# Routed attention: two of four heads selected by GpSimd, and VectorE's maximum put right behind its reciprocal

## The chip, the cores and the metric

The kernel runs on one core of a Trainium2 chip. The metric is the device time of one execution in microseconds. Five engines work side by side, each in the order of its own instructions, and wait for one another through semaphores: TensorE (PE in the profile), VectorE (DVE), ScalarE (ACT), GpSimd (POOL) and SyncE (SP), which issues transfers.

## The reference

The program takes 64 samples of 36 image tokens and 77 text tokens, T = 113 tokens of width 256, through four layers: a state-space mixer, routed attention, grouped attention and routed experts. The change lies in routed attention. It has 16 heads of width 64, and each sample uses the four that its router scored highest, scaled by a gate g:

```python
dist = softmax(mean(x @ Wr + br, axis=1))
top_vals, top_idx = top_k(dist, 4)
Qk = take_along_axis(Q, idx, axis=1) * g      # Q = x @ Wq + bq, Kk and Vk likewise
scores = einsum('bksd,bktd->bkst', Qk, Kk) / sqrt(64)
attn = softmax(scores, axis=-1)
out = einsum('bkst,bktd->bksd', attn, Vk)     # then @ Wo + bo, added to h
```

## The kernel before, in words

The phases run one after another. In the routed phase a first part normalises and transposes all samples into `r_xnt`, a second part (`route`, L979) finds for every sample the four heads (`heads`) and their gates (`picks`), and a third (`routed_attention`, L1056) computes the attention, one sample a step. Only this third part changes.

Rather than projecting all 16 heads, it copies for each sample the q, k and v weights of its four heads, each times its gate, into `wsel` (two buffers) and their biases into `bsel` (eight slots), and projects with those. The head's number is read from `heads` into a register of the copying engine (`value_load`), and the copy's source address is computed from it.

The order of work is written out by hand. `in_steps` (L773) runs a list of pairs of a lag and a function on each engine: in step i the function works on sample i minus its lag. The lags are SEL 0, QKV 1, SC 2, EX 3, TR 4, O 5, OUT 6. The first 8 steps are written out, then a hardware loop makes seven turns of 8 steps, and six steps empty the pipeline. In step i, with s for the sample of each function, each engine does in this order:

- GpSimd: copies the current x of sample i into `xcur` (L1124); multiplies the exponentials of i-3 by the reciprocal sums (L1129); adds the output bias to h of i-5 (L1135).
- ScalarE: four exponentials with their sums for i-3 (L1152); copies the attention output of i-5 with its bias to SBUF (L1166); the transposed weights of i-4 (L1159); v of i-1 (L1144).
- VectorE: the reciprocal of the sums of i-3 (L1205); the residual of i-6 (L1211); select for sample i, four heads, each a register load, a product of 128x384 for the weights (L1180) and one of 64x3 for the biases (L1183); the row maximum of the scores of i-2 and its negative, scaled (L1197, L1200); q and k of i-1 with their bias to SBUF (L1192).
- PE: output of i-6 (L1265); weighted v of i-5 (L1257); the turn of the weights of i-4 (L1248); scores of i-2 (L1240); projection of i-1, q and k first (L1226), then v (L1232).
- SyncE: stores h of i-7 and loads h of i-2.

There is one buffer for the scores (`psc`). So the scores of a sample wait until the exponentials of the sample before it have read it (`wait(pe, a_ex, s)`), and its maximum waits for the scores. PE's projection waits for x (`g_x`) and the selection (`d_sel`). The selection of sample s waits until the projection of s-2 has read the weight buffer (`t_qkv`) and until ScalarE has used the bias slot of s-8 (`a_ot`).

Of the kernel before, what the change touches and what calls it, by code (L numbers as in the profile page):

```python
# [8 lines left out]
ALU = mybir.AluOpType  # L9
# [7 lines left out]
P = 128  # L17
# [6 lines left out]
KD = D // P  # L24
# [748 lines left out]
def in_steps(eng, stages, items, lead, unroll=4, base=0):  # L773


    tail = max(lag for lag, _ in stages)

    def step(i, t):
        for lag, work in stages:
            if not isinstance(i, int) or 0 <= i - lag < items:  # L780
                work(i + (base - lag), (t - lag) % unroll)

    for i in range(lead):
        step(i, i % unroll)
    with eng.Fori(0, (items - lead) // unroll) as m:
        for t in range(unroll):
            step(unroll * m + (lead + t), t)
    for i in range(items, items + tail):
        step(i, i % unroll)


def wait(eng, sem, value):

    if not isinstance(value, int) or value > 0:
        eng.wait_ge(sem, value)
# [117 lines left out]
HEADS = 16  # L913
ACTIVE = 4
DH = 64
# [3 lines left out]
def routed_phase(nc, io, idf, h_in, h_out):  # L919

    with ExitStack() as ctx:
# [52 lines left out]
        with ExitStack() as inner:  # L974
            n = Memory(nc, inner, "ra_")
            routed_attention(nc, n, inner, idf, xnt, wqkv, bcol, wo, bo, picks, heads, h_in, h_out)
# [79 lines left out]
def routed_attention(nc, m, ctx, idf, xnt, wqkv, bcol, wo, bo, picks, heads, h_in, h_out):  # L1056
    A = ACTIVE
    UNROLL = 8
    wsel = [m.sb(f"wsel{b}", [P, KD, 3, A, DH]) for b in (0, 1)]
    bsel = m.sb("bsel", [P, UNROLL, 3, KD])  # L1060
# [10 lines left out]
    h = [m.sb(f"h{b}", [P, D]) for b in range(UNROLL)]  # L1071
# [6 lines left out]

    g_x = m.sem("g_x")
    d_sel = m.sem("d_sel")  # L1080
    t_qkv = m.sem("t_qkv")
    d_qk = m.sem("d_qk")
    a_v = m.sem("a_v")
# [9 lines left out]
    a_ot = m.sem("a_ot")  # L1093
# [5 lines left out]
    N = SAMPLES  # L1099
    SEL, QKV, SC, EX, TR, O, OUT = range(7)  # L1100
    LEAD = 8
# [18 lines left out]
    @block.gpsimd  # L1120
    def _(pool):
        def current(s, t):
            wait(pool, t_qkv, (s - 1) * 2)
            pool.tensor_copy(xcur[t % 2][:], xnt[:, :, bass.ds(s * T, T)]).then_inc(g_x, 1)  # L1124

        def normal(s, t):
            pool.wait_ge(d_rec, s + 1)
            tile = pr[t % 2][0:T, :, :]
            pool.tensor_tensor(tile, tile, rec[t % 2][0:T, :].unsqueeze(2).to_broadcast([T, A, T]), ALU.mult)\  # L1129
                .then_inc(g_pn, 1)  # L1130

        def out_bias(s, t):
            pool.wait_ge(loaded[t], 32 * (s // UNROLL + 1) if isinstance(s, int) else (s - t) * 4 + 32)
            tile = h[t][0:T, :]
            pool.tensor_tensor(tile, tile, bo[0:T, :], ALU.add).then_inc(g_bo, 1)  # L1135

        in_steps(pool, [(SEL, current), (EX, normal), (O, out_bias)], N, LEAD, UNROLL)

    @block.scalar
    def _(act):  # L1140
# [31 lines left out]
    @block.vector  # L1172
    def _(dve):
        def select(s, t):
            wait(dve, t_qkv, (s - 1) * 2)
            wait(dve, a_ot, s - 7)
            for a in range(A):
                rows = slice(DH * (a % 2), DH * (a % 2) + DH)
                head = dve.value_load(heads[0:1, bass.ds(s, 1), a:a + 1].rearrange("p s a -> p (s a)"), min_val=0, max_val=HEADS - 1)
                dve.tensor_scalar(wsel[t % 2][:, :, :, a, :],  # L1180
                                  wqkv[:, :, bass.ds(head, 1), :].rearrange("p k h (x d) -> p k (h x) d", x=3),
                                  picks[:, bass.ds(s, 1), a:a + 1].rearrange("p s a -> p (s a)"), None, ALU.mult)
                ins = dve.tensor_scalar(bsel[rows, t, :, a // 2],  # L1183
                                        bcol[rows, bass.ds(head, 1), :].rearrange("p h x -> p (h x)"),
                                        picks[rows, bass.ds(s, 1), a:a + 1].rearrange("p s a -> p (s a)"), None, ALU.mult)
            ins.then_inc(d_sel, 1)

        def biased(s, t):
            dve.wait_ge(t_qkv, s * 2 + 1)
            wait(dve, t_sc, s - 1)  # L1190
            bias = bsel[:, t, 0:2, :].rearrange("p x k -> p (x k)")
            dve.tensor_tensor(qk[t % 2][:], pqk[t % 2][:, 0:C].rearrange("p (c t) -> p c t", c=4),  # L1192
                              bias.unsqueeze(2).to_broadcast([P, 4, T]), ALU.add).then_inc(d_qk, 1)

        def highest(s, t):
            dve.wait_ge(t_sc, s + 1)
            dve.tensor_reduce(top[0:T, :].rearrange("p (x y) -> p x y", x=2), scored, AX_X, ALU.max).then_inc(d_mx, 1)  # L1197
            dve.wait_ge(d_mx, s + 1)
            wait(dve, a_ex, s - 1)
            dve.tensor_scalar(neg[t % 2][0:T, :], top[0:T, :], -DH ** -0.5, None, ALU.mult).then_inc(d_neg, 1)  # L1200

        def inverse(s, t):
            dve.wait_ge(a_ex, s + 1)
            wait(dve, g_pn, s - 1)
            dve.reciprocal(rec[t % 2][0:T, :], tot[t % 2][0:T, :]).then_inc(d_rec, 1)  # L1205

        def residual(s, t):
            dve.wait_ge(g_bo, s + 1)
            dve.wait_ge(t_out, s + 1)
            tile = h[t][0:T, :]  # L1210
            dve.tensor_tensor(tile, tile, pout[0:T, 0:D], ALU.add).then_inc(d_h, 1)  # L1211

        in_steps(dve, [(EX, inverse), (OUT, residual), (SEL, select), (SC, highest), (QKV, biased)], N, LEAD, UNROLL)

    @block.tensor
    def _(pe):
        def project(s, t):
            w = wsel[t % 2]
            x = xcur[t % 2]
            pe.wait_ge(g_x, s + 1)  # L1220
            pe.wait_ge(d_sel, s + 1)
            wait(pe, d_qk, s - 1)
            for c in range(4):
                part = w[:, :, c // 2, 2 * (c % 2):2 * (c % 2) + 2, :].rearrange("p k a d -> p k (a d)")
                for k in range(KD):
                    ins = pe.matmul(pqk[t % 2][:, c * T:(c + 1) * T], part[:, k, :], x[:, k, :],  # L1226
                                    start=(k == 0), stop=(k == KD - 1))
            ins.then_inc(t_qkv, 1)
            wait(pe, a_v, s)
            part = w[:, :, 2, :, :].rearrange("p k a d -> p k (a d)")  # L1230
            for k in range(KD):
                ins = pe.matmul(pv[0:T, 0:D], x[:, k, :], part[:, k, :], start=(k == 0), stop=(k == KD - 1))  # L1232
            ins.then_inc(t_qkv, 1)

        def scores(s, t):
            pe.wait_ge(d_qk, s + 1)
            wait(pe, a_ex, s)
            for a in range(A):
                rows = slice(DH * (a % 2), DH * (a % 2) + DH)
                ins = pe.matmul(scored[:, a % 2, a // 2, :], qk[t % 2][rows, a // 2, :], qk[t % 2][rows, 2 + a // 2, :],  # L1240
                                start=True, stop=True)
            ins.then_inc(t_sc, 1)

        def turn_weights(s, t):
            pe.wait_ge(g_pn, s + 1)
            wait(pe, a_tr, s)
            for a in range(A):
                ins = pe.transpose(ptr[0:T, a * T:(a + 1) * T], pr[t % 2][0:T, a, :], idf[0:T, 0:T])  # L1248
            ins.then_inc(t_tr, 1)

        def weighted(s, t):
            pe.wait_ge(a_tr, s + 1)
            pe.wait_ge(a_v, s + 1)
            wait(pe, a_ot, s)
            for a in range(A):
                at = (a // 2) * T
                ins = pe.matmul(po[DH * (a % 2):DH * (a % 2) + DH, at:at + T], v[t % 4][0:T, a, :], prt[t % 2][0:T, a, :],  # L1257
                                start=True, stop=True)
            ins.then_inc(t_o, 1)

        def output(s, t):
            pe.wait_ge(a_ot, s + 1)
            wait(pe, d_h, s)
            for k in range(KD):
                ins = pe.matmul(pout[0:T, 0:D], ot[t % 2][:, k, :], wo[:, k, :], start=(k == 0), stop=(k == KD - 1))  # L1265
            ins.then_inc(t_out, 1)

        in_steps(pe, [(OUT, output), (O, weighted), (TR, turn_weights), (SC, scores), (QKV, project)], N, LEAD, UNROLL)


# [964 lines left out]
```

## Time and profile before

| | us |
|---|---|
| median of three runs | 4591.37 (4586.84 to 4593.23) |
| profiled execution | 4583.86 |
| span of its profile | 4582.1 |
| routed attention, from the first copy of x to the last residual | 2212.6 to 2720.0 |

The span is the time between the first and the last instruction of one profiled execution; the execution's own time is 1.8 us longer. Busy times are those in which an engine executes; a wait is put down to what ended it. Instructions are given with their line number, the tile written and the tiles read. PEclk or granted clock is the share of TensorE's full clock.

### The profile page before, as it was taken

The page shows a single profiled execution, that of the slowest core. Times are in us where ns is not written, and L with a number is a line of the kernel's source. Part 1 is how long each engine was busy: PE and PEld are TensorE (multiplying, and loading weights), DVE is VectorE, ACT ScalarE, POOL GpSimd, SP SyncE. Part 2 cuts the span into 40 slices and gives each one's busy share as a digit, 9 for nine tenths or more (in the row PEclk, how much of TensorE's full clock was granted, in tenths as well). Part 3 has the DMA queues.
Part 4 walks back from the last instruction along what each step waited for, and adds up shares of the span by engine and source line. Part 5 has one row for each costly group of instructions (what it writes and reads, how often), then busy time and mean ns, then how long its engine had stood idle before and what let it go on. Part 6 is the DMA issues. An engine that isn't in the chain of part 4 may idle for free. (4 is left out here: it accounts for less than half of the span.)

```text
span 4582.1 us, 58665 instructions
## 1 busy us (share of the span) xinstructions
PE 3674.0 (80%) x17806; PEld 2248.7 (49%) x17806; DVE 2992.7 (65%) x3876; ACT 1973.0 (43%) x3772; POOL 2418.8 (53%) x1778
## 2 busy tenths in 40 slices
PE   4788878877777888766788865999999995498990
PEld 2344434433333444335666653666666664366660
DVE  2988998989988899895566665666665655200112
ACT  4666666666666666641233331333333342221210
POOL 4777777777777777772222223444444432730225
PEclk8999999989989999996788876999999996599995
DMA  2000000000000000003011022000000002442656
GB/s 68 14 22 22 22 22 19 11 22 22 18 18 22 22 22 13 9 8 97 22 29 31 29 62 57 20 27 23 27 23 27 24 29 62 150 165 94 177 143 147
DMA packets 167141, 211.06 MB, mean 46 GB/s; under 512 B 15472, under 2 KB 151344, under 8 KB 166640
## 3 DMA queue, kind: packets, MB, share of 16 engines
q1 hardware_dynamic: 153424, 171.00, 12.3%
q0 software_dynamic: 12288, 33.57, 3.0%
q10 hardware_dynamic: 1184, 3.58, 0.2%
q8 instruction: 109, 1.79, 0.2%
q14 instruction: 136, 1.11, 0.1%
HBM read 137.52 MB, written 70.58 MB: 45 GB/s over the span
## 5 line engine op out<-in xcount | busy, mean ns | idle before, releaser
L340 POOL TENSOR_TENSOR m_dbu<-m_du,m_bs 128x904 f32<-128x904 f32 x512 | 1080.0, 2120 | 281.7 <-DVE m_hs L552 274.7
L552 DVE TENSOR_TENSOR_SCAN m_hs<-m_da,m_dbu 128x904 f32<-128x904 f32 x512 | 1041.8, 2035 | 78.6 <-ACT m_da L484 62.1
L674 PE MATMUL m_py<-m_hs,idf 128*128 128x452 f32 x2048 | 949.4, 589 | 1.2 <-DVE m_hs L565 1.2
L484 ACT ACTIVATE m_da<-m_delta,m_nega 128x448 f32<-128x448 f32 x1024 | 604.9, 627 | 206.2 <-DVE m_hs L552 195.3
L565 DVE TENSOR_TENSOR m_hs<-m_hs,m_pc 128x904 f32<-128x904 f32 x512 | 560.9, 1095 | 66.7 <-PE m_pc L665 51.8
L674 PEld LDWEIGHTS m_py<-m_hs,idf 128*128 128x128 f32 x2048 | 421.6, 207 | 261.8 <-issue 240.4
L1447 POOL TENSOR_TENSOR ga_pr<-ga_pr,ga_rec 113x1808 f32<-113x1808 f32 x64 | 205.5, 3211 | 558.2 <-DVE ga_rec L1522 558.2
L665 PE MATMUL m_pc<-m_bc,m_sel 96*128 96x452 bf16 x512 | 195.2, 381 | 264.5 <-DVE m_hs L565 264.4
L2100 DVE COPY ex_ans<-ex_pd 128x512 f32<-128x512 f32 x32 | 22.1, 692 | 461.0 <-PE ex_pd L2153 461.0
L1518 DVE TENSOR_REDUCE ga_tot<-ga_pr 113x16 f32<-113x1808 f32 x64 | 130.3, 2036 | 295.3 <-ACT ga_pr L1463 295.3
L1470 ACT ACTIVATE ga_prt<-ga_ptr 113x452 f32<-113x452 f32 x256 | 140.1, 547 | 328.4 <-PE ga_ptr L1600 324.3
L665 PEld LDWEIGHTS m_pc<-m_bc,m_sel 96*128 96x128 bf16 x512 | 50.3, 98 | 437.5 <-DVE m_hs L565 418.3
L473 ACT ACTIVATE m_bs<-m_pp 128x452 f32<-128x452 f32 x256 | 139.6, 545 | 239.9 <-PE m_pp L661 239.9
L1621 PE MATMUL ga_px<-ga_wo,ga_ot 128*113 128x256 f32 x1024 | 236.5, 384 | 0.6 <-ACT ga_ot L1477 0.6
L2142 PE MATMUL ex_pu<-ex_xt,e_wi 128*128 128x512 f32 x512 | 227.5, 603 | 2.3 <-ACT ex_xt L2083 2.3
L2153 PE MATMUL ex_pd<-e_wo,ex_hid 128*128 128x256 f32 x1024 | 225.0, 380 | 1.4 <-ACT ex_hid L2088 1.4
L630 PE MATMUL m_pp<-m_xnt,m_w 128*128 128x452 f32 x512 | 218.1, 548 | 5.8 <-ACT m_upad L405 2.9
L2088 ACT ACTIVATE ex_hid<-ex_pu 128x512 f32<-128x512 f32 x128 | 76.4, 597 | 337.1 <-PE ex_pu L2142 337.1
L1542 PE MATMUL ga_px<-g_xnt,ga_wq 128*128 (+1 forms) x512 | 211.6, 557 | 12.3 <-DVE ga_qm L1494 7.5
L661 PE MATMUL m_pp<-m_bc,m_sel 96*128 96x452 bf16 x256 | 103.7, 405 | 137.1 <-ACT m_bs L473 68.4
L1180 DVE TENSOR_SCALAR ra_wsel<-r_wqkv,r_picks 128x384 f32 x256 | 137.4, 537 | 108.8 <-issue 71.8
L2153 PEld LDWEIGHTS ex_pd<-e_wo,ex_hid 128*128 128x128 f32 x1024 | 193.2, 190 | 30.0 <-ACT ex_hid L2088 3.0
(264 smaller groups left out, 6805.1 us busy)
## 6 DMA issues: line engine op xcount, KB each, us to landing
e_wi<-in_ewi SPq DMA_DIRECT2D x16, 1024.0 KB, 5.1
e_wo<-in_ewo SPq DMA_DIRECT2D x16, 1024.0 KB, 7.7
m_patches<-in_patches SPq DMA_DIRECT2D x16, 768.0 KB, 5.8
places<-ga_zero SPq DMA_DIRECT2D x64, 128.0 KB, 1.7
ex_tok<-places SPq DMA_DIRECT2D x16, 512.0 KB, 8.8
answers<-ex_ans SPq DMA_DIRECT2D x16, 512.0 KB, 9.4
h<-m_fresh SPq DMA_DIRECT2D x16, 448.0 KB
m_h<-h SPq DMA_DIRECT2D x16, 448.0 KB
```

The source lines that it names most:

```text
L340: pool.tensor_tensor(dbu[i % 4][:], du[b][:, 2 * jp:2 * jp + 2].rearrange("p j s t -> p j (s t)"), bs[:, n, :].unsqueeze(1).to_broadcast([ ...
L484: ins = act.activation(da[i % 2][:, j * C:(j + 1) * C].rearrange("p (s t) -> p s t", s=QUAD)[:, :, 1:T], delta[b][:, 2 * jp + j, :, 1:T], ...
L552: dve.tensor_tensor_scan(cell[:].rearrange("p j c -> p (j c)"), da[i % 2][:, 0:2 * C], dbu[i % 4][:].rearrange("p j c -> p (j c)"), 0.0, A ...
L565: dve.tensor_tensor(cell[:], cell[:], pc[:, 0:C].unsqueeze(1).to_broadcast([P, 2, C]), ALU.mult)\
L630: ins = pe.matmul(pp[:, 0:C], weight[:, k, j * P:(j + 1) * P], xnt[:, k, :], start=(k == 0), stop=(k == KD - 1))
L665: pe.matmul(pc[:, 0:C], sel[:, NS + i % NS, :], bc[b][:], start=True, stop=True).then_inc(t_c, 1)
L674: ins = pe.matmul(py[:, j, 0:C], idf[:, :], hs[i % 4][:, j, :], start=(n == 0), stop=(n == NS - 1))
L1447: pool.tensor_tensor(tile, tile, rec[0:T, :].unsqueeze(2).to_broadcast([T, KV * REP, T]), ALU.mult)\
L1542: ins = pe.matmul(px[:, a, 0:C], w[:, k, a, :], xnt[:, k, cols], start=(k == 0), stop=(k == KD - 1))
L1621: ins = pe.matmul(px[0:T, 1, 0:D], ot[t % 2][:, x, r, :], wo[:, x, r, :], start=(x == 0 and r == 0), stop=(x == 1 and r == REP - 1))
L2142: ins = pe.matmul(pu[f % 2][:], wi[b][:, k, f * P:(f + 1) * P], xt[b][:, k, :], start=(k == 0), stop=(k == KD - 1))
L2153: ins = pe.matmul(pd[r][:, g % 2, :], hid[b][:, f, g * P:(g + 1) * P], wo[b][:, f, :], start=(f == 0), stop=(f == FT - 1))
```

## The change

Three edits, all in `routed_attention`:

- VectorE's `select` handles heads 0 and 1 only.
- GpSimd gets a `select` for heads 2 and 3, with `tensor_tensor` and a broadcast gate. It loads both head numbers into registers first, then issues the two weight products, waits for them, issues the two bias products and waits for those. GpSimd's order in a step becomes: normalisation of i-3, current x of i, select of i, output bias of i-5. The copy of x stood before the normalisation until now. PE's projection waits for the two new semaphores as well.
- VectorE's order in a step becomes reciprocal of i-3, maximum and negative of i-2, residual of i-6, select of i, bias of i-1. The maximum stood behind select until now.

```diff
+    g_wsel = m.sem("g_wsel")
+    g_sel = m.sem("g_sel")
...
-        in_steps(pool, [(SEL, current), (EX, normal), (O, out_bias)], N, LEAD, UNROLL)
+        def select(s, t):
+            wait(pool, t_qkv, (s - 1) * 2)
+            wait(pool, a_ot, s - 7)
+            found = [pool.value_load(heads[0:1, bass.ds(s, 1), a:a + 1].rearrange("p s a -> p (s a)"), min_val=0,
+                                     max_val=HEADS - 1) for a in (2, 3)]
+            for a in (2, 3):
+                gate = picks[:, bass.ds(s, 1), a:a + 1]
+                pool.tensor_tensor(wsel[t % 2][:, :, :, a, :],
+                                   wqkv[:, :, bass.ds(found[a - 2], 1), :].rearrange("p k h (x d) -> p k (h x) d", x=3),
+                                   gate.unsqueeze(3).to_broadcast([P, KD, 3, DH]), ALU.mult).then_inc(g_wsel, 1)
+            pool.wait_ge(g_wsel, s * 2 + 2)
+            for a in (2, 3):
+                rows = slice(DH * (a % 2), DH * (a % 2) + DH)
+                pool.tensor_tensor(bsel[rows, t, :, a // 2],
+                                   bcol[rows, bass.ds(found[a - 2], 1), :].rearrange("p h x -> p (h x)"),
+                                   picks[rows, bass.ds(s, 1), a:a + 1].rearrange("p s a -> p (s a)").to_broadcast([DH, 3]),
+                                   ALU.mult).then_inc(g_sel, 1)
+            pool.wait_ge(g_sel, s * 2 + 2)
+
+        in_steps(pool, [(EX, normal), (SEL, current), (SEL, select), (O, out_bias)], N, LEAD, UNROLL)
...
-            for a in range(A):
+            for a in (0, 1):
...
-        in_steps(dve, [(EX, inverse), (OUT, residual), (SEL, select), (SC, highest), (QKV, biased)], N, LEAD, UNROLL)
+        in_steps(dve, [(EX, inverse), (SC, highest), (OUT, residual), (SEL, select), (QKV, biased)], N, LEAD, UNROLL)
...
+            pe.wait_ge(g_wsel, s * 2 + 2)
+            pe.wait_ge(g_sel, s * 2 + 2)
```

## Rows read from the trace of the kernel before

**Rows 1.** The page, its first part: busy time of each engine, share, instructions.

```profile
PE 3674.0 (80%) x17806; PEld 2248.7 (49%) x17806; DVE 2992.7 (65%) x3876; ACT 1973.0 (43%) x3772; POOL 2418.8 (53%) x1778
```

**Rows 2.** Stretches: length, each engine's busy time, granted clock, DMA share, GB/s.

```profile
2257.00:2704.00 447.00, 363.10 (x2507) 302.12 (x2508) 277.72 (x740) 157.16 (x684) 113.72 (x170) 0.87 0.11 30
2900.00:3000.00 100.00, 100.00 (x804) 64.11 (x803) 62.26 (x67) 33.96 (x59) 42.32 (x30) 1.00 0.09 26
```

**Rows 3.** Groups by line, same stretch: count, busy us, mean ns, idle.

```profile
L1129 POOL TENSOR_TENSOR ra_pr<-ra_pr,ra_rec 113x452 f32<-113x452 f32 x57 | 53.7, 941 | 183.4 <-DVE ra_rec L1205 183.4
...
L1135 POOL TENSOR_TENSOR ra_h<-ra_h,r_bo 113x256 f32<-113x256 f32 x57 | 41.5, 729 | 0.0
...
L1197 DVE TENSOR_REDUCE ra_top<-ra_psc 113x4 f32<-113x452 f32 x57 | 35.8, 628 | 1.8
...
L1124 POOL COPY ra_xcur<-r_xnt 128x226 f32 x56 | 21.0, 375 | 146.1 <-PE ra_pv L1232 146.1
```

**Rows 4.** Waits, same stretch: waiter, waited for, total us, times, longest.

```profile
ACT ra_pr L1152 <- DVE ra_neg L1200: 82.7, 50, 3.3
...
DVE ra_rec L1205 <- ACT ra_pr L1152: 52.6, 53, 2.5
```

**Rows 5.** Timeline of VectorE: start us, us, instruction, idle before it.

```profile
2499.19 0.18 DVE L1205 RECIPROCAL ra_rec<-ra_tot 113x4 f32<-113x4 f32 x1 [0.90 <-ACT ra_pr L1152]
...
2500.34 0.94 DVE L1180 TENSOR_SCALAR ra_wsel<-r_wqkv,r_picks 128x384 f32 x1 [0.66 <-ACT ra_ot L1166]
...
2503.57 0.42 DVE L1180 TENSOR_SCALAR ra_wsel<-r_wqkv,r_picks 128x384 f32 x1 [0.48 <-issue]
...
2504.26 0.63 DVE L1197 TENSOR_REDUCE ra_top<-ra_psc 113x4 f32<-113x452 f32 x1
2504.93 0.17 DVE L1200 TENSOR_SCALAR ra_neg<-ra_top 113x4 f32<-113x4 f32 x1
...
2506.62 0.18 DVE L1205 RECIPROCAL ra_rec<-ra_tot 113x4 f32<-113x4 f32 x1 [0.90 <-ACT ra_pr L1152]
...
2516.13 0.18 DVE L1205 RECIPROCAL ra_rec<-ra_tot 113x4 f32<-113x4 f32 x1 [2.46 <-issue]
```

**Rows 6.** Timeline of TensorE: two steps.

```profile
2499.88 2.83 PE L1226 MATMUL ra_pqk<-ra_xcur,ra_wsel 128*128 128x113 f32 x16
2502.51 1.91 PE L1232 MATMUL ra_pv<-ra_wsel,ra_xcur 128*113 128x256 f32 x4
...
2506.73 0.65 PE L1240 MATMUL ra_psc<-ra_qk 64*113 64x113 f32 x8 [0.30 <-ACT ra_pr L1152]
2507.32 2.04 PE L1226 MATMUL ra_pqk<-ra_xcur,ra_wsel 128*128 128x113 f32 x16
2509.19 1.03 PE L1232 MATMUL ra_pv<-ra_wsel,ra_xcur 128*113 128x256 f32 x4
...
2511.55 0.65 PE L1248 MATMUL ra_ptr<-idf,ra_pr 113*113 113x113 f32 x4
```

**Rows 7.** Timeline of ScalarE: first exponential and the copy of v.

```profile
2505.13 0.36 ACT L1152 ACTIVATE ra_pr<-ra_psc,ra_neg 113x113 f32<-113x113 f32 x1 [0.29 <-DVE ra_neg L1200]
...
2510.26 0.38 ACT L1144 ACTIVATE ra_v<-ra_pv 113x256 f32<-113x256 f32 x1 [2.74 <-PE ra_pv L1232]
```

**Rows 8.** GpSimd: timeline, then single lines with ns min/median/max, first, last start.

```profile
2500.35 0.73 POOL L1135 TENSOR_TENSOR ra_h<-ra_h,r_bo 113x256 f32<-113x256 f32 x1
...
L305 POOL TENSOR_TENSOR m_rstd<-m_mv,m_half x16: 192/203/221, 29.4 to 1804.1; 113x4 f32<-113x4 f32 x16
...
L1438 POOL TENSOR_TENSOR ga_turned_q<-ga_qm x64: 1132/1146/1159, 2808.8 to 3722.8; 128x452 f32<-128x452 f32 x64
...
L1447 POOL TENSOR_TENSOR ga_pr<-ga_pr,ga_rec x64: 3208/3211/3213, 2856.4 to 3791.1; 113x1808 f32<-113x1808 f32 x64
```

**Rows 9.** Single lines of select on VectorE, same columns.

```profile
L1180 DVE TENSOR_SCALAR ra_wsel<-r_wqkv,r_picks x256: 402/420/955, 2213.6 to 2700.4; 128x384 f32 x128
...
L1179 DVEq TENSOR_LOAD <-r_heads x256: 297/305/559, 2212.6 to 2699.6; - x128
```

## The prediction

> **What bounds the kernel now.** The page comes first, to find how much of the span the changed stage holds. TensorE is busy 80% of the span and VectorE 65% [rows 1], but those are averages over four phases. The chain of waits on the page belongs to the expert phase at the end, so it says nothing of this change. The table of stretches and the groups by line are next: the stretch 2257 to 2704 us is nearly all loop of the routed attention. It shows 57 maxima (L1197) in 447 us, 7.84 us a sample, with PE 363, DVE 278, ACT 157 and POOL 114 us busy and a granted clock of 0.87 [rows 2, 3]. No engine is full: PE is busy 81%, so a ring of waits sets the step.
>
> The table of waits names the ring. ScalarE's exponentials wait 82.7 us in 50 cases for VectorE's negated maximum, and VectorE's reciprocal waits 52.6 us in 53 cases for the exponentials [rows 4]. The timelines give it in order. In the step from 2499.19 to 2506.62, VectorE does the reciprocal at 2499.19, the residual, four heads of select (first weight product at 2500.34, last at 2503.57), the maximum at 2504.26 and its negative at 2504.93. Only then can the exponentials begin (2505.13), and VectorE idles 0.90 us until their end lets the next reciprocal start at 2506.62 [rows 5, 7]. So the step is reciprocal to maximum 5.07, maximum to exponential 0.87, exponential to reciprocal 1.49: 7.43 us, with everything in series. Select is 3.92 us of it (2500.34 to 2504.26), with 1.15 us of reciprocal, residual and register work in front of its first product. The stretch's mean is longer, for one because of the loop's branch: the reciprocal at 2516.13 comes behind 2.46 us idle with "issue" as the reason [rows 5], where a step has 0.90 otherwise. The loop has seven such turns of 8 samples.
>
> **The change, part by part: the order of VectorE.** With the maximum right behind the reciprocal, the negative of sample s-2 is ready before residual, select and bias. Select then lies beside ScalarE's and PE's work and is no longer in front of the exponentials. What is late next has to be found among three rings.
>
> Ring one runs over ScalarE and PE. The maximum needs the scores; the scores need the single score buffer, freed by the exponentials of the sample before; and the exponentials stand in ScalarE's queue behind the copy of v, which needs PE's last product of the step. At full clock: exponentials to reciprocal 1.49, to the scores' first product 0.11 (2506.62 to 2506.73), scores to qk product 0.59, qk to v product 1.87, v product to ScalarE's copy 1.07 (2509.19 to 2510.26), the copy 0.38 [rows 6, 7]. Sum 5.51 us. PE's own work is nearly as long: 4.82 us from the scores (2506.73) to the turn (2511.55), and 0.65 for the turn, 5.47 us [rows 6]. At the lower clock level the same products of qk take 2.83 us and not 2.04, those of v 1.91 and not 1.03: 1.67 more [rows 6]. A granted 0.87 is 26% of the time at 1.2 GHz; with less PE idle in front of it I take 0.92, between this and the 1.00 of the grouped stage, where PE is busy throughout [rows 2]: 16%, so 0.27 us a step. The bounds are 0 and 0.43 (26%). Ring one: 5.8 us.
>
> Ring two is VectorE. Reciprocal to maximum is now the scores (0.11 + 0.65) and a wake of 0.04, 0.80; maximum to negative 0.67; negative to first weight product 1.23 (0.17, and the 1.15 above less the 0.09 that the reciprocal takes to be issued); from that to the second 1.08 (the mean of the three from 2500.34 to 2503.57); the last head's rest 0.69 (2503.57 to 2504.26); bias 0.63, of the same 452 columns as the maximum's 0.63 [rows 5]. Sum 5.10 us without waiting for GpSimd.
>
> **What moves to GpSimd.** Per sample: two weight products of 128x384, two bias products of 64x3, two register loads with their address work, and two waits for its own results. The trace has no such product on GpSimd, so I bound it. The nearest form is the normalisation with a broadcast second operand: 941 ns for 452 elements and 3211 for 1808, that is 1.67 ns an element and 184 ns fixed [rows 3, 8]; 384 elements give 0.83 us. With two full operands it is 729 ns for 256 and 1146 for 452 [rows 3, 8], 2.13 ns an element: 1.00 us. I take 0.83, as this second operand is broadcast throughout. A small product took 0.20 us [rows 8]. So 2 x 0.83 + 2 x 0.20 = 2.06 us busy, beside 0.94 + 0.375 + 0.73 = 2.05 now [rows 3]: 4.1 us. On VectorE a head's register work paces the 1.08 us, with a register load of 0.31 in it [rows 5, 9]; GpSimd has no such row. As both loads are issued behind the current x, some 1.9 us after the normalisation starts, its engine stands about 0.6 us before the first product, and 0.3 for its own two waits: ring three is 5.0 us. If a load were free it would be 4.4; if it cost three times as much, 6.4.
>
> The Trainium skill ("GPSIMD Engine Reference", Elementwise — side-by-side cycle accounting) puts a two-input element at about 2.6 cycles on GpSimd against one on VectorE, and counsels VectorE for such work. Its page's 1.2 GHz makes that 2.17 ns, which the rows of two full operands (2.13) bear out and the broadcast rows (1.67) do not; by the page ring three would be an estimated 0.4 us longer and still not the longest.
>
> Behind the waiting GpSimd stand, in its order, normalisation, x, select, and the bias of h. PE's project now waits for GpSimd's select of the same sample, but that is issued a step ahead: its last product would end some 4.2 us after the reciprocal, while project needs it 0.70 us into the next step (6.2 or later). That margin of 2 us hides it; a load that is late by more than this costs its excess. X copied behind the normalisation (0.3 to 1.6 us into the step) is needed at that same point, so its move costs nothing. The transfers of h (SP's queue) wait only for the residual and are not passed by anything.
>
> **The two engines disturb each other.** VectorE's weight product takes 420 ns in the median and 955 at most; the long one of this step (0.94) is that beside GpSimd's addition (2500.34 on VectorE, 2500.35 on GpSimd, 0.73 long), and it ends 0.20 us after it [rows 5, 8, 9]. Now one of four is hit, 0.53 us. Then GpSimd is busy 4.1 us in a step of under 6, so I expect both remaining products and one small one to be hit in part: 0.2 to 1.7 us, and I take 0.7, nearer to one hit than to all. Ring two: 5.8 us. GpSimd loses perhaps 0.5 in turn and stays at 5.5.
>
> The Trainium skill ("SBUF — State Buffer", Who interferes with whom) says of this that a VectorE operation in a two-port mode and a GpSimd operation exclude each other for a whole instruction. The trace agrees for VectorE as the loser (0.95 for 0.42). By the rule at its hardest each of the two products would wait for a whole 0.83 us one: that is the first rival below.
>
> **The sum.** Three rings of 5.8, 5.8 and 5.5 us that hand over to one another: 5.9 us a step. The branch: VectorE's gap was 2.46 us; in front of it is then a slack of about 0.1 to 0.4, so some 2.2 us in 8 samples, 0.3 each, with GpSimd's own now larger branch beside it. 6.2 us instead of 7.84: 56 looped samples save 56 x 1.64 = 92 us. The eight steps outside I leave at nothing. Of the profiled execution's 4583.9 us that leaves 4492. The median of the three runs is 7.5 us above the profiled execution, so I forecast **4499 us**.
>
> **The rivals.**
> 1. GpSimd and VectorE really exclude each other: 5.10 + 2 x 0.83 + 0.3 for the small ones, 7.06, and 0.3 for the branch: 7.36. Saving 27 us, 4564; with the half of it 6.8, 4533. For it: the 955 ns. Against: GpSimd stands idle in part of each step while it waits for registers. This is the wide upper side, 4530 to 4575.
> 2. GpSimd becomes the bound and the kernel is **slower**. It decides from a GpSimd step of 7.84 us, that is 2.8 us more than 5.0: 1.4 us more for each head's register work. At twice that it is 10.6 us: 56 x 2.8 = 157 us slower; just beyond the point, at 9.0, it is 65 us, 4656. For it: nothing in this trace shows a register load on GpSimd, and the branch gap of a now long body. Against: VectorE's load is 0.31 of the 1.08 us of a head, and GpSimd's would have to be several times that.
> 3. The reorder gives nothing, as the exponentials are held by v's copy at the low clock: ring one at 1.2 GHz throughout is 5.51 + 1.67 = 7.18, with 0.3 and a wait for GpSimd 7.8: 4591. The 0.87 of the present stage speaks against it.
> 4. Everything fits: full clock, collisions within the slack, 5.6 with the branch: 56 x 2.24 = 125 us saved, 4466 or less.
>
> **How the numbers follow.** Forecast (steps of 5.7 to 6.75 us, 4471 to 4530) 0.57; rival 1 0.20; rival 2 0.07; rival 3 0.04; rival 4 0.12. The range takes in the forecast's own range, the better half of rival 1 and a little of rival 4: 4458 to 4550. A difference of 0.2% (9 us) is what a measurement can tell: faster 0.90, same 0.03, slower 0.07.
>
> **What would show it.** In the changed kernel the exponentials' wait for the negative is nearly gone and they wait behind v's copy; VectorE's maximum follows the reciprocal by 0.8 us and waits for the scores; weight products on GpSimd take 0.83 us; VectorE's take between 0.42 and 1.2; PE is over 90% busy from 2257 us on, and its clock 0.90 or more. Wrong would be: PE's qk product waiting for GpSimd's selection (rival 2), a maximum that follows at once and a PE that still waits over 1.5 us a step, or weight products of VectorE with a mean over 1 us (rival 1).

## The result, and the profile after

The changed kernel takes 4452.3 us in the median of four runs (4442.6 to 4459.6), the kernel before 4592.3 (4586.8 to 4595.9): ratio 0.9695, with a 95% interval of 0.9672 to 0.9717. That is 140 us less, where 92 were forecast, and the time lies 6 us below the lower end of the range. The direction and the place were right, and the size of the gain was not.

The table of stretches of the changed kernel has the columns of [rows 2]: length, busy time of PE, of its weight loads, of VectorE, ScalarE and GpSimd, granted clock, DMA share, GB/s.

```profile
2263.00:2564.00 301.00, 300.29 (x2442) 247.59 (x2441) 206.83 (x500) 148.55 (x669) 235.84 (x390) 1.00 0.15 43
```

Such a stretch of the loop holds some 55 samples in 301 us, where [rows 2] has 57 in 447. PE is busy 300.3 of 301 us, at the full clock, where it was busy 81% at 0.87. From the first reciprocal to the last the stage takes 341.0 us, before 484.6: 144 us less. (A step is, here and below, the mean distance of two reciprocals in the loop's 56 steps: 7.84 us before, 5.42 now.) The loop has 135 us of this, 56 x 2.42, and the steps in front of it and behind it the other 8. Of the 144 us, 20 are missing in the span of this profiled execution, since other stages took longer in it: 9 in the grouped stage (1032 us for 1023) and 5 each in the mixer and the experts, which the change does not touch. The medians differ by 140.

Its waits in that stretch (waiter, waited for, us in total, times, longest) show that the ring of [rows 4] is gone:

```profile
ACT ra_v L1165 <- PE ra_pv L1255: 152.9, 56, 2.8
DVE ra_top L1218 <- PE ra_psc L1263: 33.7, 55, 0.7
...
POOL ra_wsel L1146 <- issue: 27.7, 56, 0.9
...
DVE ra_rec L1226 <- ACT ra_pr L1173: 15.9, 47, 0.6
```

The exponentials' wait for VectorE's negative, 82.7 us before, does not appear at all. The maximum waits for the scores (0.6 us a step), as the order demands. PE's products wait for nothing that the table has; of PE it shows little more than a third of a microsecond a step in front of weight loads. Its timeline, which answers [rows 6], shows why:

```profile
2401.79 0.65 PE L1263 MATMUL ra_psc<-ra_qk 64*113 64x113 f32 x8
2402.37 2.04 PE L1249 MATMUL ra_pqk<-ra_xcur,ra_wsel 128*128 128x113 f32 x16
2404.25 1.03 PE L1255 MATMUL ra_pv<-ra_wsel,ra_xcur 128*113 128x256 f32 x4
2405.11 1.03 PE L1288 MATMUL ra_pout<-r_wo,ra_ot 128*113 128x256 f32 x4
2406.07 0.61 PE L1280 MATMUL ra_po<-ra_prt,ra_v 113*64 113x113 f32 x8
2406.61 0.65 PE L1271 MATMUL ra_ptr<-idf,ra_pr 113*113 113x113 f32 x4
2407.19 0.55 PE L1263 MATMUL ra_psc<-ra_qk 64*113 64x113 f32 x6
```

From scores to scores 5.40 us, and no row has an idle time in front. VectorE and GpSimd in the same kernel (start, length, idle before it) answer [rows 5] and [rows 8]:

```profile
2396.28 0.18 DVE L1226 RECIPROCAL ra_rec<-ra_tot 113x4 f32<-113x4 f32 x1
2397.08 0.63 DVE L1218 TENSOR_REDUCE ra_top<-ra_psc 113x4 f32<-113x452 f32 x1 [0.63 <-PE ra_psc L1263]
...
2398.92 0.42 DVE L1201 TENSOR_SCALAR ra_wsel<-r_wqkv,r_picks 128x384 f32 x1 [0.67 <-issue]
2399.26 0.79 DVE L1204 TENSOR_SCALAR ra_bsel<-r_bcol,r_picks 64x3 f32 x1
2400.11 0.42 DVE L1201 TENSOR_SCALAR ra_wsel<-r_wqkv,r_picks 128x384 f32 x1
...
2400.80 0.63 DVE L1213 TENSOR_TENSOR ra_qk<-ra_pqk,ra_bsel 128x452 f32<-128x452 f32 x1
2401.68 0.18 DVE L1226 RECIPROCAL ra_rec<-ra_tot 113x4 f32<-113x4 f32 x1 [0.24 <-ACT ra_pr L1173]
```

```profile
2396.53 0.94 POOL L1131 TENSOR_TENSOR ra_pr<-ra_pr,ra_rec 113x452 f32<-113x452 f32 x1
2397.41 0.37 POOL L1126 COPY ra_xcur<-r_xnt 128x226 f32 x1
2398.25 1.77 POOL L1146 TENSOR_TENSOR ra_wsel<-r_wqkv,r_picks 128x384 f32 x2 [0.46 <-issue]
2400.21 0.64 POOL L1152 TENSOR_TENSOR ra_bsel<-r_bcol,r_picks 64x3 f32 x2 [0.19 <-POOL ra_wsel L1146]
2400.92 0.72 POOL L1137 TENSOR_TENSOR ra_h<-ra_h,r_bo 113x256 f32<-113x256 f32 x1
2401.93 0.94 POOL L1131 TENSOR_TENSOR ra_pr<-ra_pr,ra_rec 113x452 f32<-113x452 f32 x1 [0.28 <-DVE ra_rec L1226]
```

The maximum follows the reciprocal by 0.80 us, as forecast, and GpSimd's two weight products take 1.77 us together. Both engines have a little slack left: VectorE 0.24 us before the reciprocal, GpSimd 0.28 after it. So VectorE's ring is 5.16 us and GpSimd's 5.12, just under PE's 5.40.

### The profile page after: what moved, and what is told of

Same layout as the page of the kernel before. It is cut to its first block and busy times, and to the rows that moved or that the text cites. A ratio compares the mean times of both kernels' runs of the same rounds, so it can differ in the third digit from the quotient of the medians.

```text
span 4457.9 us, 58961 instructions
## 1 busy us (share of the span) xinstructions
PE 3620.6 (81%) x17806; PEld 2202.0 (49%) x17806; DVE 2921.4 (66%) x3620; ACT 1968.1 (44%) x3772; POOL 2562.8 (57%) x2035
## 5 line engine op out<-in xcount | busy, mean ns | idle before, releaser
L2111 ACT ACTIVATE ex_hid<-ex_pu 128x512 f32<-128x512 f32 x128 | 76.5, 597 | 339.0 <-PE ex_pu L2165 339.0
L1644 PEld LDWEIGHTS ga_px<-ga_wo,ga_ot 128*113 128x113 f32 x1024 | 176.7, 177 | 39.0 <-ACT ga_ot L1500 1.4
```

What stands on the lines that cost most here:

```text
L1644: ins = pe.matmul(px[0:T, 1, 0:D], ot[t % 2][:, x, r, :], wo[:, x, r, :], start=(x == 0 and r == 0), stop=(x == 1 and r == REP - 1))
```

## The experiments

**The reorder alone and the offload alone.** The prediction took both edits together. The first kernel has only VectorE's new order:

```diff
-        in_steps(dve, [(EX, inverse), (OUT, residual), (SEL, select), (SC, highest), (QKV, biased)], N, LEAD, UNROLL)
+        in_steps(dve, [(EX, inverse), (SC, highest), (OUT, residual), (SEL, select), (QKV, biased)], N, LEAD, UNROLL)
```

> Kernel before with the new order of VectorE alone (maximum right behind the reciprocal), all four heads selected by VectorE. Theory A (three rings: PE's own work, ScalarE with PE, VectorE's serial work): VectorE's ring is 5.10 us of the changed kernel plus two heads of 1.08 us, 7.26 us a step against 7.84 before, so 25 to 40 us faster than before (4550 to 4568), PE idle about 1.8 us a step and its clock below 0.95. Rival B (the series through the exponentials was what cost, the reorder brings most of the gain): steps near 5.6 to 6 us and over 100 us faster. Rival C (the branch of VectorE's long loop body goes with the number of its instructions): the branch step stays at about 9.5 us here.

Measured 4568.7 us, ratio to before 0.9968 (0.9956 to 0.9981): 14 us faster, steps of 7.61 us. Most steps are 7.07 to 7.71 us, with a median of 7.35, near VectorE's ring of 7.26; the branch step is 9.8, so rival C held too. The gain is under the 25 us expected, as the branch step and some of 8.4 us raise the mean. PE idles 1.3 us a step, not 1.8, and its clock is 0.88. Four heads of VectorE are a full step by themselves: taking them out of the way of the exponentials leaves them the bound.

The second has only the offload, with VectorE's old order (the same two lines the other way round in the changed kernel).

> Changed kernel with the old order of VectorE: two heads on GpSimd, maximum behind select. Theory A: the serial chain is 7.43 us less two heads of 1.08, 5.27, plus up to 0.6 for GpSimd's products in front of VectorE's: 5.4 to 5.9 us a step, so at least three quarters of the gain of 140 us is there without the reorder (4452 to 4485). Rival B (the reorder brings most of it): steps of 6.5 us or more, under half of the gain (above 4520).

Measured 4498.4 us, 0.9813 (0.9787 to 0.9840): 85 us faster, 60% of the gain, steps of 6.29 us. Neither side was right: it lies between Theory A's (5.9 us, 4485 at most) and rival B's (6.5 us, 4520 at least). 14 and 85 make 99, not 140: the two edits need one another. Why the second kernel stands 0.9 us a step above PE's own 5.40 is the next question.

**What the offload alone still loses.** Its chain should have been 5.27 us. Is what it takes beyond that VectorE waiting behind GpSimd's products? The next kernel keeps the old order and leaves the selection of heads 2 and 3 out altogether; their weights are a constant written once. GpSimd's order is that of the kernel before, too, with the copy of x in front of the normalisation.

```diff
-            for a in range(A):
+            for a in (0, 1):
...
+        for b in (0, 1):
+            pool.memset(wsel[b][:], 0.01).then_inc(g_fill, 1)
+        pool.memset(bsel[:], 0.01).then_inc(g_fill, 1)
+        pool.wait_ge(g_fill, 3)
         in_steps(pool, [(SEL, current), (EX, normal), (O, out_bias)], N, LEAD, UNROLL)
```

> Kernel before with heads 0 and 1 selected by VectorE in the old order, and heads 2 and 3 by nobody (leaves out their selection; their weights are a constant). Against the kernel with the offload alone it lacks only GpSimd's products. Theory X (the 0.85 us a step that the offload alone was slower than its serial chain of 5.27 is VectorE waiting behind GpSimd's products): chain 5.27 plus one collision with the bias of h at most 0.5, steps of 5.40 to 5.8, weight products of VectorE between 0.42 and 0.7, 115 to 140 us faster than before. Rival Y (it is register work or the queue of ScalarE): steps of 6.1 or more, as with the offload.

Measured 4449.4 us, 0.9705 (0.9684 to 0.9726), steps of 5.51 us: Theory X. VectorE's timeline in this kernel and then in the one with the offload alone:

```profile
2402.88 0.92 DVE L1187 TENSOR_SCALAR ra_wsel<-r_wqkv,r_picks 128x384 f32 x1 [0.67 <-ACT ra_ot L1171]
2403.73 0.21 DVE L1190 TENSOR_SCALAR ra_bsel<-r_bcol,r_picks 64x3 f32 x1
2404.07 0.42 DVE L1187 TENSOR_SCALAR ra_wsel<-r_wqkv,r_picks 128x384 f32 x1
2404.51 0.23 DVE L1190 TENSOR_SCALAR ra_bsel<-r_bcol,r_picks 64x3 f32 x1
2404.76 0.63 DVE L1204 TENSOR_REDUCE ra_top<-ra_psc 113x4 f32<-113x452 f32 x1
```

```profile
2401.87 0.58 DVE L1201 TENSOR_SCALAR ra_wsel<-r_wqkv,r_picks 128x384 f32 x1 [0.65 <-ACT ra_ot L1187]
2402.37 0.21 DVE L1204 TENSOR_SCALAR ra_bsel<-r_bcol,r_picks 64x3 f32 x1
...
2403.09 0.63 DVE L1201 TENSOR_SCALAR ra_wsel<-r_wqkv,r_picks 128x384 f32 x1 [0.51 <-issue]
2403.74 0.69 DVE L1204 TENSOR_SCALAR ra_bsel<-r_bcol,r_picks 64x3 f32 x1
2404.46 0.63 DVE L1218 TENSOR_REDUCE ra_top<-ra_psc 113x4 f32<-113x452 f32 x1
```

From the first weight product to the maximum it is 1.88 us in the one and 2.59 in the other, 0.71 more in these two steps (the medians over the loop are 1.88 and 2.68). That is about the 0.78 by which the steps differ, so in the old order it is GpSimd's selection of two heads that holds up VectorE's. In the changed kernel the same stretch, first weight product to the bias of q and k, is 1.88 us again (2398.92 to 2400.80), although a small product there takes 0.79 us for 0.23. The 1.88 of the kernel without GpSimd's selection is not free of delay either: its first product takes 0.92 us for 0.42, beside GpSimd's addition of the bias. Undisturbed, in the kernel with the reorder alone, the last two heads take 1.72 us (2379.16 to 2380.88); by this, an estimate, the changed kernel still loses 0.16 us a step:

```profile
2379.16 0.42 DVE L1180 TENSOR_SCALAR ra_wsel<-r_wqkv,r_picks 128x384 f32 x1 [0.66 <-issue]
...
2380.88 0.63 DVE L1192 TENSOR_TENSOR ra_qk<-ra_pqk,ra_bsel 128x452 f32<-128x452 f32 x1
```

This is the second thing that the reorder does: select comes later in the step, when GpSimd's first product is nearly over, and of the 0.56 us by which the small product is late most lies beside the register work for the second head.

**Other splits of the heads.** Three heads on GpSimd and one on VectorE:

```diff
-            for a in (2, 3):
+            for a in (1, 2, 3):
...
-            for a in (0, 1):
+            for a in (0,):
```

> Changed kernel with three heads on GpSimd and one on VectorE. Theory A: GpSimd's step is now about 5.1 us and a head adds a load of 0.57, a product of 0.83 to 0.95 and a bias product of 0.2 to 0.4, of which 1.6 to 1.9 show: 6.7 to 7.0 us a step, GpSimd the bound, 80 to 100 us slower than the changed kernel (4535 to 4555), PE idle 1.4 us a step and its granted clock below 1.00. Rival (GpSimd's register work is hidden and collisions fall as VectorE has one head): 5.8 us, 25 us slower.

Measured 4483.7 us, 0.9782 (0.9759 to 0.9806), 40 us slower than the changed kernel (by the ratios to before), steps of 6.00 us. The theory's 6.7 was too much and the rival's 5.8 too little. GpSimd is the bound, as the theory had it, but the third head adds 0.9 us to its 5.12, not 1.6: its timeline has three weight products in 2.39 to 2.40 us, 0.80 each. A product of 0.83 and a small one of 0.19, less the 0.13 that the second product no longer loses to VectorE (0.83 us for 0.96), make 0.89, an estimate that leaves nothing for the third load.

```profile
2404.20 0.94 POOL L1131 TENSOR_TENSOR ra_pr<-ra_pr,ra_rec 113x452 f32<-113x452 f32 x1
2405.08 0.37 POOL L1126 COPY ra_xcur<-r_xnt 128x226 f32 x1
2406.00 2.40 POOL L1146 TENSOR_TENSOR ra_wsel<-r_wqkv,r_picks 128x384 f32 x3 [0.55 <-issue]
```

PE is idle for up to 1.11 us in front of the products of q and k, 0.6 us a step on average and not 1.4, and its clock is 1.00, not below it (stretch 2300 to 2500 us).

One head on GpSimd and three on VectorE:

> Changed kernel with one head on GpSimd and three on VectorE. Theory A (VectorE's ring, 5.16 us in the changed kernel, plus 1.08 for a head): steps of 6.2 to 6.5 with PE idle 0.8 to 1.1, 40 to 60 us slower than the changed kernel. Rival (collisions set VectorE's pace; with GpSimd less busy they go): under 6.0. On the branch: VectorE's loop body is about 305 instructions long here, 372 before (2.8 us from its branch to the next instruction) and 237 in the changed kernel (0.28). If the gap is a matter of a body too long for what is held, it is either of the two values; if it grows with length, about 1.5 us.

Measured 4494.9 us, 0.9797 (0.9773 to 0.9820), 46 us slower than the changed kernel run beside it, steps of 6.22 us on average, at the theory's lower end. The usual step is 5.81, though, so neither theory had it apart: by VectorE's ring alone it would be under 6.0, and the branch makes up the rest. VectorE's reciprocals show it:

```profile
2403.71 0.16 DVE L1226 RECIPROCAL ra_rec<-ra_tot 113x4 f32<-113x4 f32 x1
...
2412.29 0.18 DVE L1226 RECIPROCAL ra_rec<-ra_tot 113x4 f32<-113x4 f32 x1 [2.35 <-issue]
```

The step is 8.58 us with the branch in it. The trace puts 2.8 to 3.0 us between VectorE's branch and its next instruction here, with 301 instructions from branch to branch; before it was 2.8 to 3.0 with 372, in the changed kernel 0.28 with 237. In these kernels it is one of two values and does not grow from 301 to 372.

**The bounds check of the head's number.** The kernel before without `min_val` and `max_val` was to give a body length between the others, and to show what the check costs.

```diff
-                head = dve.value_load(heads[0:1, bass.ds(s, 1), a:a + 1].rearrange("p s a -> p (s a)"), min_val=0, max_val=HEADS - 1)
+                head = dve.value_load(heads[0:1, bass.ds(s, 1), a:a + 1].rearrange("p s a -> p (s a)"))
```

> Kernel before without the bounds check of the head's number behind each register load (32 instructions less in VectorE's loop body, 340 for 372). A head's register work falls by the 0.02 to 0.06 us of that instruction: at most 0.2 us a step, 3 to 12 us faster than before. The gap behind VectorE's branch: with bodies of 301 and 372 instructions it was 2.8 us, with 237 0.28; theory: 2.8 here as well, rival: in between.

Measured 4599.2 us, 1.0019 (1.0003 to 1.0035): 11 us *slower* in the median, steps of 8.02 us. The edit did not remove the check. VectorE's checks are the instructions `SEQ_ASSERT`; in the stretch 2257 to 2704 us they stood at the load (L1179) before, and now stand at each of the two products that use the number:

```profile
L1179 DVEq SEQ_ASSERT  x228: 23/23/31, 2257.4 to 2700.2; - x114
```

```profile
L1180 DVEq SEQ_ASSERT  x223: 23/23/31, 2257.6 to 2701.7; - x112
...
L1183 DVEq SEQ_ASSERT  x223: 23/23/23, 2257.8 to 2702.0; - x112
```

That is 64 in the loop's body for 32, and the body has 404 instructions for 372. Heads now follow by 1.08 to 1.19 us. Behind the branch it is 2.8 to 3.1 us. So the kernel says nothing on lengths below 372, nor what a check costs that is left out.

**Is it PE's work or the ring through the copy of v?** In the changed kernel both come out at 5.40. To tell them apart PE gets less to do: only half of the output projection.

```diff
-            for k in range(KD):
-                ins = pe.matmul(pout[0:T, 0:D], ot[t % 2][:, k, :], wo[:, k, :], start=(k == 0), stop=(k == KD - 1))
+            for k in (0,):
+                ins = pe.matmul(pout[0:T, 0:D], ot[t % 2][:, k, :], wo[:, k, :], start=(k == 0), stop=True)
```

> Changed kernel, output projection of routed attention with only the first of its two weight halves (leaves out half of that sum): PE's work falls by 0.48 us a step to 4.92. Theory P (PE's throughput alone sets the step of 5.40): steps of 4.95 to 5.1, 20 to 30 us faster than the changed kernel. Rival R (the ring v product, copy of v, exponentials, scores, qk product, worked out as 5.41 in the changed kernel, sets it too): steps stay at 5.40, PE idles 0.4 to 0.5 us in front of the scores, and the time is that of the changed kernel within 5 us.

Measured 4440.9 us, 0.9687 (0.9660 to 0.9713), steps of 5.42 us as in the changed kernel (whose ratio is 0.9695): rival R, the ring through the copy of v. PE stands idle, 0.4 us a step, and the step does not move:

```profile
2404.29 0.65 PE L1271 MATMUL ra_ptr<-idf,ra_pr 113*113 113x113 f32 x4
2405.30 0.65 PE L1263 MATMUL ra_psc<-ra_qk 64*113 64x113 f32 x8 [0.36 <-ACT ra_pr L1173]
```

Then the ring is broken as well: ScalarE copies v a step later.

```diff
-        in_steps(act, [(EX, weights), (O, out_biased), (TR, turned), (QKV, project)], N, LEAD, UNROLL)
+        in_steps(act, [(EX, weights), (O, out_biased), (TR, turned), (SC, project)], N, LEAD, UNROLL)
```

> Changed kernel with half of the output projection left out, as before, and with ScalarE's copy of v one step later, so that the exponentials no longer stand behind it. Theory R (the ring through the copy of v held the kernel with half an output projection at 5.40): the ring is broken, PE's work is 4.92 us, VectorE's and GpSimd's rings are near 5.1 to 5.2, so steps of 5.1 to 5.3, 6 to 17 us faster than the changed kernel, with VectorE or GpSimd no longer waiting for the exponentials. Rival (the order of VectorE and GpSimd, not the copy of v, held it): steps stay at 5.40.

Measured 4424.4 us, 0.9642 (0.9614 to 0.9671), steps of 5.10 us: Theory R. The whole gain is 25 us, more than the 17 expected, since the steps ahead of the loop fall to 4.5 us, which I had not counted; the stage is 317.4 us long for 340.9. The changed kernel once more, run beside it:

> The changed kernel itself, once more, as the mark for the kernels run beside it. Steps of 5.40 us, clock 1.00 in the loop, 138 to 142 us faster than before.

Measured 4449.2 us, 0.9709 (0.9691 to 0.9728), steps of 5.42 us and the clock at 1.00, 134 us below the kernel before of those runs and so a little short of the 138 expected.

The late copy alone, with everything computed:

> Changed kernel with ScalarE's copy of v one step later, everything computed. Theory P and R (PE's work and the ring through the copy of v are both 5.40 us, so freeing one leaves the other): steps stay at 5.40, the start of the stage and the branch step lose under 3 us, the time is that of the changed kernel within 5 us (4444 to 4452). Rival (only the ring holds it): steps of 5.1 to 5.3 and 6 us or more faster.

Measured 4451.4 us, 0.9697 (0.9681 to 0.9713), steps of 5.46 us on average, by turns 5.0 to 5.2 and 5.6 to 6.0: nothing gained in the time, and 2 us in the stage (339.0), as PE's 5.40 is still there. PE is busy 198.9 of 200 us (columns as in [rows 2]):

```profile
2300.00:2500.00 200.00, 198.92 (x1614) 164.00 (x1614) 137.03 (x331) 104.33 (x442) 152.96 (x259) 1.00 0.15 43
```

**A faster kernel.** Both have to give way together. ScalarE keeps its late copy of v, and PE's work falls if the normalised weights and v are bfloat16, which the turn and the weighted sum then read. This rounds these two operands.

```diff
-    v = [m.sb(f"v{b}", [P, A, DH]) for b in range(4)]
+    v = [m.sb(f"v{b}", [P, A, DH], BF16) for b in range(4)]
+    pn = [m.sb(f"pn{b}", [P, A, T], BF16) for b in (0, 1)]
...
-            pool.tensor_tensor(tile, tile, rec[t % 2][0:T, :].unsqueeze(2).to_broadcast([T, A, T]), ALU.mult)\
+            pool.tensor_tensor(pn[t % 2][0:T, :, :], tile, rec[t % 2][0:T, :].unsqueeze(2).to_broadcast([T, A, T]), ALU.mult)\
```

> As the last, and the normalised attention weights and v in bfloat16 (GpSimd writes the weights so; the turn and the weighted sum of v run in it), so that PE has less to do. The turn took 0.58 us and the weighted sum 0.54 at float32; at half of each PE's work falls to 4.85 us, below VectorE's ring of 5.1 to 5.2. Theory: steps of 5.05 to 5.2, 10 to 20 us faster than the changed kernel. Rival: PE gains nothing from the type (its loads of weights set the pace): steps stay at 5.40.

Measured 4415.8 us, 0.9618 (0.9603 to 0.9633), steps of 5.10 us: 36 us under the late copy alone, which ran beside it, and 35 to 42 under the changed kernel by the ratios (0.9695 and 0.9709 in its two measurements). Turn and weighted sum are short, and no engine waits long:

```profile
2402.04 0.29 PE L1287 MATMUL ra_po<-ra_prt,ra_v 113*64 113x113 bf16 x4
2402.26 0.42 PE L1278 MATMUL ra_ptr<-ra_idb,ra_pn 113*113 113x113 bf16 x4
2402.72 0.65 PE L1270 MATMUL ra_psc<-ra_qk 64*113 64x113 f32 x8
```

More was gained than the 20 us expected. In the stage it is 24 us (316.8 from the first reciprocal to the last, for 341.0), 18 of them in the loop (56 x 0.32) and the rest ahead of it. The other 11 or more are not placed. The same kernel with the old order of ScalarE:

> The faster kernel without its late copy of v: attention weights and v in bfloat16, ScalarE's order as in the changed kernel. Theory R: the ring through the copy of v is still 5.40 us and holds the step there though PE has only 4.80 us of work, so PE idles about 0.6 us in front of the scores and the kernel is within 5 us of the changed one. Rival (PE's work was all that held it): steps of 5.1 and about 30 us faster, as with both edits.

Measured 4447.1 us, 0.9680 (0.9664 to 0.9696), steps of 5.42 us, PE idle 0.48 us in front of the scores: Theory R.

```profile
2402.86 0.42 PE L1278 MATMUL ra_ptr<-ra_idb,ra_pn 113*113 113x113 bf16 x4
2403.76 0.65 PE L1270 MATMUL ra_psc<-ra_qk 64*113 64x113 f32 x8 [0.48 <-ACT ra_pr L1178]
```

The stage is as long as the changed kernel's to 0.1 us (340.9), and the time is 5 us below its median of the first runs. Less work for PE alone gains nothing in the stage, and the late copy alone 2 us.

## Why the prediction was wrong

What bounds the kernel, the serial chain and the three rings were right, each ring close to what its rows gave: ring one 5.51 at full clock (5.41 measured), ring two 5.10 without GpSimd (5.16 with it), ring three 5.0 (5.12). The step of the prediction that failed is what it added to them. The forecast's step was 6.2 us: 5.8 for the longest ring, 0.1 for the hand-over and 0.3 for the branch. The measured one is 5.42: 5.40, nothing and 0.02. The difference of 0.78 us is 44 us over 56 steps. The eight steps outside the loop, left at nothing, saved 8 us more. The stage gave 52 us more than forecast by this, and the medians 48 (140 for 92). Either of two additions, the clock and the collisions, would have made the longest ring 5.8, so both had to fail. Term by term:

- **The clock, 0.27 us on ring one.** I carried over part of the loss of the stage as it was. In the changed kernel, with PE busy all the time, the granted clock was 1.00. It was 1.00 too with the offload alone, where PE was busy 87% (174.5 of 200 us) and waited 1.2 us at most, and with three heads on GpSimd (90%, 1.1 us). With the reorder alone, where a wait of PE lasts 1.6 us on average and 3.0 at most, it was 0.88, with 83% busy. The stage of before, with waits of 2.0 and 2.5 us, had 0.87. These are the stretches of the reorder alone, the offload alone, and three heads on GpSimd:

```profile
2300.00:2500.00 200.00, 166.58 (x1153) 137.81 (x1152) 117.61 (x342) 69.89 (x312) 52.88 (x79) 0.88 0.11 31
```

```profile
2300.00:2500.00 200.00, 174.54 (x1406) 143.31 (x1406) 131.49 (x288) 87.60 (x380) 131.37 (x224) 1.00 0.13 37
```

```profile
2300.00:2500.00 200.00, 180.20 (x1459) 147.57 (x1456) 91.70 (x233) 88.54 (x398) 162.26 (x300) 1.00 0.13 38
```

  The low clock went with the long waits that the change removed, and I kept a loss after taking away what it went with. That the waits cause it is argued from these kernels; no run changed the waits alone. The price was misread as well: the 2.83 us of the products of q and k in [rows 6] are not all at the lower level. The clock fell about 1 us after their start:

```profile
2499.90:2500.90 1.00, 1.00 (x11) 1.00 (x10) 0.56 (x1) 0.18 (x1) 1.00 (x2) 1.00 0.30 82
2501.00:2504.30 3.30, 3.30 (x14) 2.84 (x13) 2.29 (x9) 0.00 (x0) 0.07 (x1) 0.50 0.14 39
```

  In the kernel with the reorder alone the same 16 products take 3.61 us, with the clock at 0.52 from 2405.6 to 2409.0 us. So the lower level costs them 1.57 us and not 0.79, with v 2.45 and not 1.67.

```profile
2405.51 3.61 PE L1226 MATMUL ra_pqk<-ra_xcur,ra_wsel 128*128 128x113 f32 x16
```

- **Collisions, 0.7 us on ring two.** They happen, and are as large as thought: the first small product of a step takes 0.77 us on average where it took 0.22, and GpSimd's own second product 0.96 where the first takes 0.83. But the weight products are hit less than before (0.43 us on average, before 0.55), and VectorE's ring is 5.16 us with all of it, 0.06 above my 5.10. The step that failed is adding the delay of an instruction to the ring. Between two heads VectorE waits for register work in any case, and most of a delay beside that work costs the ring nothing (0.40 of 0.56 us by the estimate above). In the old order, where GpSimd's products fall into the middle of select, such collisions do cost 0.7 to 0.8 us; so the size was right for a kernel that was not the changed one.
- **The branch, 0.3 us.** I took VectorE's gap of 2.46 us as a property of the branch. It went with the length of VectorE's loop body, which the offload cut from 372 instructions to 237. With the reorder alone, whose body has 373, the branch step stayed at 9.8 us; with the offload alone, 236, it was 6.32, like the others. In the changed kernel the reciprocal of the branch step waits 0.58 us and for the exponentials, where [rows 5] has 2.46 with "issue":

```profile
2434.44 0.18 DVE L1226 RECIPROCAL ra_rec<-ra_tot 113x4 f32<-113x4 f32 x1 [0.58 <-ACT ra_pr L1173]
```

  The branch step and the one after it now take 5.77 and 5.22 us, 0.02 us a step over the usual. That GpSimd's body grew to 204 instructions cost nothing: 0.27 us behind its branch. The edit removed this cost as a side effect, which I had not reckoned with. What else differs between the bodies was not varied, so the length is what it went with and not a shown cause.
- **The hand-over of three nearly equal rings, 0.1 us**, is nil: every usual step is 5.40 us.
- **ScalarE, 0.1 us on ring one.** Copy of v and exponentials were added at 0.38; the copy's successor starts 0.28 us after it.

The terms that held: the weight product on GpSimd (0.83 us from the broadcast rows, 0.827 in the median of its trace), the small one 0.2 (0.19 where undisturbed), GpSimd's register load 0.29 us, about VectorE's 0.31; PE never waited for the new selection, and x moved behind the normalisation cost nothing.

Of the rivals the fourth happened, to which I had given 0.12, and the step came out below even its 5.6. The first, exclusion of the two engines, is real as a mechanism and was bounded too high, as each of its waits was counted in full. The Trainium skill ("SBUF — State Buffer", Who interferes with whom) says that whoever issues first has the shared ports for its whole instruction, and that the other is blocked. The trace agrees: the small product of 0.23 us that starts at 2399.26, beside GpSimd's second product, lasts 0.79 and ends at 2400.05, 0.03 us after the pair of GpSimd's products. The second rival would have needed a GpSimd step above 7.84 us; with three heads it was 6.00, so it was never near. The third, in which the order gives nothing because ring one stays at the lower clock, had the right ring, but it ran at full clock.

The range was too narrow below. Its end, 4458, is a step of 5.46 us by the forecast's own sum, so it left room for every addition to be nothing, though the text gave the clock and the collisions lower bounds of 0 and 0.2 and the branch none. But the longest ring was still shorter than its rows (5.40 for 5.51), by which the loop alone leads to 4456, and the 8 us outside the loop came on top. The additions are not independent either: in the changed kernel a PE that no longer waits had the full clock, the three rings handed over at no cost, and the collisions were hidden, all at once.

## What to carry to other kernels

When an edit removes the wait that sets a step, sum the rings that are left at the full clock and at nothing for collisions first, and ask of each addition whether its cause is still there after the edit. Two rings of the same length hide one another: the late copy and the cheaper matmuls gained 2 us and nothing in the stage alone and 24 us together, and reorder and offload gained 14 and 85 us alone and 140 together. A delay by contention belongs on a ring only as far as the delayed engine has no register work or wait beside it: 0.56 us of one product came to 0.16 here, by the estimate above.

## What the runs showed of the hardware

- VectorE's return to the start of its loop took 0.28 us with 237 instructions in the body and 2.8 us or more with 301, 372, 373 and 404. GpSimd with 283 needed 0.25. Where between 237 and 301 VectorE's changes was not tried, and why it does is open.
- In the stretch 2300 to 2500 us PE's clock was 1.00 in the changed kernel and eight of the others, with PE 87 to 100% busy and no wait over 1.2 us; 0.97 with three heads on VectorE, whose PE is 90% busy and waits up to 1.9 us; and 0.87 to 0.88 in the kernel before, the reorder alone and the kernel without bounds (79 to 83% busy, waits up to 3 us and more).
- Without its bounds the load of the head's number had no check, and the two products that use the number had one each. VectorE's loop body grew by 32 instructions to 404, and the kernel was 11 us slower in the median (1.0019, 1.0003 to 1.0035).
